# Mixing two groups in one visit, moving the homes of the split rows, and reordering the opening and last turn

**Profiler page.** The page is one execution under the profiler, slowest core; times in us unless marked ns, Lnnn a source line. Parts: engine busy times, 40 slices in busy tenths (PEclk is TensorE's granted clock), DMA queues, the critical chain, the costliest instruction groups (busy, mean ns, idle before and its releaser), DMA issues. The chain is left out here.

```text
span 323.7 us, 8243 instructions
## 1 busy us (share of the span) xinstructions
PE 284.5 (88%) x2225; PEld 204.1 (63%) x2225; DVE 270.4 (84%) x537; ACT 256.8 (79%) x602; POOL 228.7 (71%) x384
## 2 busy tenths in 40 slices
PE   0474829999999999899999989999999899999983
PEld 0374715666767677667676767676767677776652
DVE  3789973999979989888989888979898887898872
ACT  2478786999999788789689969896899698886920
POOL 5307675899888657688589749895897499674920
PEclk9999676999999999799999999999999999999996
DMA  6938170846886457367745662558468657534100
GB/s 182 364 111 200 36 163 0 188 106 190 203 240 190 142 176 219 118 162 184 218 106 150 192 189 76 153 171 215 121 138 202 151 115 189 169 105 96 34 0 32
DMA packets 31377, 48.52 MB, mean 150 GB/s; under 512 B 4080, under 2 KB 11760, under 8 KB 31344
## 3 DMA queue, kind: packets, MB, share of 16 engines
q1 hardware_dynamic: 31344, 48.14, 55.3%
HBM read 44.58 MB, written 3.54 MB: 149 GB/s over the span
## 5 line engine op out<-in xcount | busy, mean ns | idle before, releaser
L686 POOL TENSOR_TENSOR xT<-xT,up_stage 128x512 f32<-128x512 f32 x64 | 89.8, 1404 | 24.9 <-DVE xT L1133 23.1
L675 POOL TENSOR_SCALAR_AFFINE_SELECT damp<-damp 128x256 f32<-128x256 f32 x128 | 65.1, 508 | 37.4 <-ACT damp L810 37.0
L851 ACT ACTIVATE corr<-corr 128x384 f32<-128x384 f32 x128 | 64.8, 517 | 12.8 <-DVE corr L1112 12.8
L1112 DVE SCALAR_TENSOR_TENSOR corr<-damp,S 128x384 f32<-128x384 f32 x128 | 66.6, 547 | 9.9 <-POOL damp L677 4.3
L1448 PE MATMUL H<-x_hi,up_hi 128*128 128x512 f32 (+1 forms) x136 | 62.8, 462 | 9.3 <-ACT xT L866 4.5
L808 ACT ACTIVATE damp<-row_log,key_log 128x256 f32<-128x256 f32 x128 | 64.3, 503 | 3.7 <-POOL key_log L661 1.5
L1101 DVE TENSOR_TENSOR hidden_lo<-xT,hidden_hi 128x512 fp32r<-128x512 f32 x68 | 60.8, 896 | 1.8 <-ACT hidden_hi L842 1.7
L1133 DVE TENSOR_TENSOR xT<-xT,H 128x512 f32<-128x512 f32 x68 | 46.3, 681 | 17.4 <-PE H L1450 12.3
L1450 PE MATMUL H<-x_hi,up_lo 128*128 128x512 f32 (+1 forms) x136 | 54.6, 402 | 0.0
L1449 PE MATMUL H<-x_lo,up_hi 128*128 128x512 f32 (+1 forms) x136 | 54.3, 399 | 0.0
L866 ACT ACTIVATE xT<-H 128x512 f32<-128x512 f32 x68 | 40.2, 591 | 15.1 <-PE H L1450 10.7
(11 more groups left out here) (194 smaller groups left out, 424.5 us busy)
## 6 DMA issues: line engine op xcount, KB each, us to landing
row_log<-logs_dram SPq DMA_DIRECT2D x32, 512.0 KB, 5.6
up_stage<-gates_dram SPq DMA_DIRECT2D x128, 128.0 KB, 4.6
key_query<-planes_dram SPq DMA_DIRECT2D x48, 128.0 KB, 3.5
planes_dram<-planes SPq DMA_DIRECT2D x4, 512.0 KB, 3.7
x<-tokens_in SPq DMA_DIRECT2D x4, 256.0 KB, 4.4
tokens_out<-x SPq DMA_DIRECT2D x4, 256.0 KB, 2.3
up_stage<-up_in SPq DMA_DIRECT2D x2, 384.0 KB, 6.0
corr<-up_in SPq DMA_DIRECT2D x2, 384.0 KB, 7.0
```

The costliest lines, as they stand in the source:

```text
L675: nc.gpsimd.affine_select(out=t[:, 0:3:2, :], in_=t[:, 0:3:2, :], compare_op=ALU.is_ge, fill=outside, base=0, pattern=[[0, 2], [1, P]], ch ...
L686: nc.gpsimd.tensor_tensor(hidden[hidden_slot[k]], hidden[hidden_slot[k]], gate_row[slot][:, :], ALU.mult).then_inc(gated_done.sem, 1)
L851: nc.scalar.activation(corr2[g % 2][:, h, :], corr[g % 2][:, h, :], ACT.Square, scale=0.5).then_inc(squared2.sem, 1)
L1112: nc.vector.scalar_tensor_tensor(out=corr[g % 2][:, h, :], in0=damp[k % T_RING][:, :, :].rearrange("p a b -> p (a b)"), scalar=1.0, in1=S[ ...
```

**Starting point.**

| | before |
|---|---|
| time, median of 3 runs | 322.42 us (321.81 to 325.37) |
| profiled execution, its own time | 325.42 us |
| span of its profile | 323.7 us, mean granted clock 0.959 |
| TensorE matmuls busy | 284.5 us (88%) |
| VectorE busy | 270.4 us (84%) |
| ScalarE busy | 256.8 us (79%) |
| GpSimd busy | 228.7 us (71%) |

**Reference program.**

```python
xn = layernorm(x)
# attention, 16 heads of width 8, window of 128 back
g, v = xn @ Wg.T + bg, xn @ Wv.T + bv
corr = dot(g_i, g_j) / (|g_i| |g_j| + 1e-8)
corr = (corr * mask + 1) / 2
denom = mean_j(corr) + 0.5
fitness = 1 / (denom * sum_i(1 / denom))
attn = softmax(corr * fitness * mask + (1 - mask) * -1e10)
a = (attn @ v) @ Wo.T + bo
# experts: top 4 of 32, capacity 256 each, plus a shared expert
y = sum_e weight * ((silu(xn @ W1[e]) * (xn @ W3[e])) @ W2[e])
z = (silu(xn @ Ws1) * (xn @ Ws3)) @ Ws2
out = x + a + y + z
```

**Modification.** Four things change. In the loop, the mixes of an even group and of the odd one after it get one start time, that of the odd one, and all start times of mixes move from 3.27 to 2.47 (a group is 2.0 later than the last, so group 0 goes from 3.27 to 4.47 and group 1 from 5.27 to 4.47). `hidden_hi0` and `hidden_hi1` take the memory of the first half of `xn` in place of `hidden_lo1` and `hidden_lo2`, which move to its second half. The waits of the first high and low steps follow these homes. The head and the last turn get new orders, of which the beginning and the end are shown.

```diff
@@ -167,8 +167,9 @@
         with ExitStack() as early_ctx:
             xn, genes = (early_ctx.enter_context(nc.sbuf_tensor(name, [P, TILES, D], f32)) for name in ("xn", "genes"))
+        hidden_hi = [sb(f"hidden_hi{i}", [P, CHUNK], f32r) for i in range(2)]
         hidden_lo += [sb(f"hidden_lo{i}", [P, CHUNK], f32r) for i in range(1, 3)]
-        hidden_hi = [sb(f"hidden_hi{i}", [P, CHUNK], f32r) for i in range(3)]
+        hidden_hi.append(sb("hidden_hi2", [P, CHUNK], f32r))
         mixed = stage_flat[:, G_RING * CHUNK:(G_RING + 1) * CHUNK].rearrange("p (a b) -> p a b", a=2)
         squares = xn
@@ -215,8 +216,8 @@
         first_time = {
             "score": (0.31, CHUNK_HEADS // 2),
-            "mix_corr": (3.27, GROUPS),
-            "mix_square": (3.27, GROUPS),
+            "mix_corr": (2.47, GROUPS),
+            "mix_square": (2.47, GROUPS),
             "mix_turn": (6.26, OCTETS),
             "up1": (1.56, PAIRS),
             "up3": (2.03, PAIRS),
@@ -264,6 +265,8 @@
                 at = first + k * spacing
                 if kind == "build" and k == 1:
                     at = 7.68
+                if kind in ("mix_corr", "mix_square"):
+                    at = first + (k | 1) * spacing
                 if kind == "correlate":
                     at = first + k // 2 + 0.1 * (k % 2)
                 at = max(at, 0)
@@ -274,105 +277,104 @@
         steps = [(kind, k, 1 if at < SLOTS_AHEAD else 0) for at, kind, k in timed]
 
         head_order = (
-            "project_values.1.1 piece_rest.3.1 turn_first.0.1 split.4.1 split.5.1 route_a.0.1 gate.0.1 "
-            "build.0.1 square_genes.2.1 square_genes.3.1 score.0.1 project_values.2.1 damp.0.1 damp.1.1 "
-            "bias_turn.0.1 sum_squares.1.1 piece_rest.4.1 split.6.1 project_values.3.1 sum_squares.2.1 "
-            "expose.0.1 sum_squares.3.1 gates_keep.0.1 up3.0.1 damp.2.1 gates_store.0.1 damp.3.1 "
-            "route_b.0.1 window.0.1 window.1.1 split.7.1 keep_values.1.1 window.2.1 rest_roots.0.1 "
-            "gate_rows.0.2 log_rows.0.1 out_bias.0.1 piece_rest.5.1 log_rows.1.1 correlate.0.1 up1.0.1 "
-            "correlate.1.1 gate_rows.0.1 log_rows.2.1 damp.4.1 score.1.1 gate_rows.1.1 route_c.0.1 "
-            "build.1.1 window.3.1 gate_rows.2.1 keep_values.2.1 window.4.1 silu.0.1 split.8.1 "
-            "gate_rows.3.1 up1.1.1 correlate.2.1 piece_rest.6.1 square.0.1 correlate.3.1 keep_values.3.1 "
-            "glu.0.1 score.2.1 square.1.1 up3.1.1 silu.1.1 piece_rest.7.1 damp.5.1 mix_corr.0.1 glu.1.1 "
-            "high.0.1 piece_rest.8.1 up1.2.1 square.2.1 square.3.1 up3.2.1 silu.2.1 low.0.1 window.5.1 "
-            "count_rest.0.1 damp.6.1 correlate.4.1 gate.1.1 damp.7.1 glu.2.1 correlate.5.1 damp.8.1 "
-            "window.6.1 log_rows.3.1 route_d.0.1 split.9.1 score.3.1 window.7.1 gate_rows.4.1 down.0.1 "
...
+            "turn_first.0.1 piece_rest.3.1 bias_turn.0.1 log_rows.0.1 project_values.1.1 split.4.1 "
+            "gate_rows.0.1 sum_squares.1.1 project_values.2.1 gates_keep.0.1 route_a.0.1 build.0.1 "
+            "square_genes.2.1 gates_store.0.1 project_values.3.1 square_genes.3.1 split.5.1 score.0.1 "
+            "damp.0.1 split.6.1 sum_squares.2.1 piece_rest.4.1 damp.1.1 sum_squares.3.1 expose.0.1 "
+            "out_bias.0.1 rest_roots.0.1 up1.0.1 route_b.0.1 window.0.1 gate_rows.1.1 up3.0.1 window.1.1 "
+            "silu.0.1 log_rows.1.1 correlate.0.1 piece_rest.5.1 damp.2.1 up1.1.1 glu.0.1 square.0.1 "
+            "correlate.1.1 up3.1.1 silu.1.1 damp.3.1 piece_rest.6.1 score.1.1 glu.1.1 up1.2.1 split.7.1 "
+            "log_rows.2.1 rest_norms.0.1 split.8.1 gate_rows.2.1 silu.2.1 gate.0.1 window.2.1 damp.4.1 "
+            "up1.3.1 piece_rest.7.1 gate_rows.3.1 square.1.1 up3.2.1 damp.5.1 gate.1.1 gate_rows.0.2 "
+            "high.0.1 correlate.2.1 keep_values.1.1 glu.2.1 window.3.1 damp.6.1 low.0.1 up3.3.1 "
+            "window.4.1 high.1.1 correlate.3.1 piece_rest.8.1 score.2.1 damp.7.1 down.0.1 silu.3.1 "
+            "log_rows.3.1 window.5.1 correlate.4.1 square.2.1 mix_corr.0.1 gate_rows.4.1 gate.2.1 "
+            "square.3.1 correlate.5.1 damp.8.1 glu.3.1 score.3.1 window.6.1 low.1.1 mix_square.0.1 "
+            "high.2.1 window.7.1 damp.9.1 correlate.6.1 up1.4.1 window.8.1 split.9.1 correlate.7.1 "
+            "window.9.1 low.2.1 square.4.1 score.4.1 damp.10.1 up3.4.1 piece_rest.9.1 correlate.8.1 "
...
         last_order = (
...
-            "window.30 up3.15 silu.15 window.31 score.15 square.28 glu.15 up1.16 square.29 correlate.30 "
-            "high.14 gate.15 up3.16 correlate.31 silu.16 sum_keep.2 mix_corr.6 square.30 add_keep.0 "
-            "square.31 low.13 mix_square.6 glu.16 mix_corr.7 low.14 mix_square.7 gate.16 down.12 "
-            "mix_keep.3 high.15 mix_turn.3 down.13 low.15 down.14 high.16 sum_keep.3 denominator.1 low.16 "
-            "fit.1 down.15 weigh.1 down.16 y_keep.0 attend.1 attend_keep.1 add_attended.1 add_keep.1 "
-            "finish.0 finish_keep.0 store.0 ")
...
+            "correlate.27 damp.30 up1.15 glu.14 window.28 square.26 low.12 score.14 high.13 window.29 "
+            "up3.15 square.27 correlate.28 gate.14 silu.15 sum_keep.2 down.11 correlate.29 damp.31 "
+            "attend.0 glu.15 window.30 down.12 attend_keep.0 low.13 square.28 window.31 score.15 "
+            "square.29 mix_corr.6 gate.15 high.14 correlate.30 correlate.31 mix_square.6 square.30 low.14 "
+            "square.31 mix_corr.7 high.15 mix_square.7 low.15 add_attended.0 mix_keep.3 add_keep.0 "
+            "mix_turn.3 up1.16 sum_keep.3 denominator.1 up3.16 silu.16 fit.1 glu.16 down.13 weigh.1 "
+            "gate.16 down.14 down.15 high.16 low.16 attend.1 attend_keep.1 down.16 add_attended.1 "
+            "y_keep.0 add_keep.1 finish.0 finish_keep.0 store.0 ")
@@ -832,9 +834,10 @@
                         expose(1)
                     if kind == "high":
-                        if k == 0 and opening:
+                        if k < 2 and opening:
+                            act.wait_ge(norm2_ready, k + 1)
+                        if k == 2 and opening:
                             act.wait_ge(unit_turned, 1)
-                            act.wait_ge(norm2_ready, CHUNKS)
                         done = glu_done.after(c, 0) if k == 0 else gated_done.after(c, k - 1)
                         act.wait_ge((glu_done if k == 0 else gated_done).sem, done)
                         act.wait_ge(down_done.sem, down_done.after(c, last_use(k, hidden_slot)))
@@ -1093,8 +1096,8 @@
                         route_gates(1)
                     if kind == "low":
-                        if k == 0 and opening:
-                            dve.wait_ge(unit_turned, 1)
+                        if k in (1, 2) and opening:
+                            dve.wait_ge(norm2_ready, k + 2)
                         dve.wait_ge(high_done.sem, high_done.after(c, k))
                         dve.wait_ge(down_done.sem, down_done.after(c, last_use(k, hidden_slot)))
                         slot = hidden_slot[k]
```

**Forecast.** The prediction took TensorE to bound the kernel through the two loop turns. From 322.4 us it took 2.5 (merging), 3.0 (opening) and 0.7 (last turn) and added 0.8 for waits: 317.0 us, range 312.5 to 321.5.

**After the run.** Run time went up by 4.3%.

The changed kernel takes 337.09 us (median of 5 runs, 333.05 to 337.86) against 321.91 us (5 runs, 321.81 to 325.37) of the kernel before: a ratio of 1.0426, 95% interval 1.0386 to 1.0466. It is slower by 15 us, where a gain of 5 us was forecast. The profiled execution after is the fastest of its five (333.05 us) and that of before stands at the slow end of its own (325.42 us), so the two traces differ by 7.6 us of span and show only half of the loss.

A forecast was written before the change was run, and what follows sets the result against it.

The forecast's parts named there:

- Merging saves 0.23 us a pair, 2.5 us in all: Loop mixes: joining two 32-matmul visits (1.43 us each) into one of 64 (2.73 us) saves 0.23 us, for 11 pairs.
- without gaps: Two loop turns: TensorE is busy 19.1 to 20.0 us of every 20, its matmuls following one another.
- Against this, 0.8 us for waits: Loop: 0.8 us taken off the gain for TensorE waiting on squares and correlate 8 waiting for a merged visit.
- the odd group's squares: Loop: the odd group is mixed 0.8 slot sooner, so TensorE may wait for its squares; within the 0.8 us.
- the correlate that waits for the paired visit: Loop: correlate 8 waits for a visit that already needs correlate 7; within the 0.8 us.
- The strongest way to end slower: Each of 12 merged visits stalls TensorE about 0.6 us, opening returns only 1 us: 326 us; slower by over 1%: 0.12.
- The opening gives back 3 us: Opening: earlier output bias and silu, one table load fewer and new homes recover about 3 of 7.3 us of gaps.
- The last turn gains 0.7 us: Last turn: one more 0.7 us block moves into TensorE's four idle times behind the last mix, 3.6 us in all.

**Why the prediction was wrong.**

**The main cause.** In the loop, each of the two sequences of a turn has a gap: TensorE has done the sum over the fits, and VectorE computes the head weights, one step after the other for some 5 us, before TensorE can go on with attend. The mix of group 0 or 4 stood in that gap. The change moved it behind attend, the step that waits for the weights. With those two mixes of a turn moved late alone, and no groups paired, the kernel took 334.5 us, against 321.7 us with every mix of the loop at its old place and the rest of the change kept: 12.8 of the 15.4 us by which the changed kernel (337.1 us) stands above that. The same delay for groups 2 and 6, which don't stand in the gap, gave 322.9 us. The cost has two parts in the trace: TensorE waits 7.3 us before attend in the two turns in place of 2.6, and behind three of these four waits its clock falls to half (granted clock 0.95 over the turns in place of 1.00, some 7 us). That the move of these two mixes costs the time is shown; how the loss divides between idle time and clock is read from the traces, since no run changed one without the other. The other 2.6 us of the pairing lie within the scatter: the intervals of the two ratios, 1.0275 to 1.0415 and 1.0386 to 1.0466, overlap. Mixing only the odd groups early, with the even ones in the gap, cost 7.7 us by itself; there TensorE waited 5.2 us for their squares.

**"Merging saves 0.23 us a pair, 2.5 us in all".** The size of the visit was right where its inputs were ready: 64 matmuls take 2.74 us at the full clock (two of the eight took 3.1 us, with a short wait for the last square). The step that failed is that only the number of visits was costed, and not the place that each had held. A mix visit was taken as 1.43 us of work that counts the same anywhere; in the gap it covered part of the wait for the weights. The loop was read as "without gaps", but its trace already had a wait of 0.4 to 0.8 us before each of the four attends, 2.6 us in all. From a full-array matmul into the mixes the traces show a pitch of 0.33 us in place of 0.23 us, a tenth of a microsecond and not what decided. The Trainium skill, TensorEngine Tiling (Array Packing), Key Properties, says that changing the tiling mode drains TensorE; the traces agree in that an entry costs something.

**"Against this, 0.8 us for waits".** This term stood for all that the new places of the mixes could cost, and it was mis-sized by a factor of about 18: the two turns took 14.7 us more in the traces. The prediction named two risks, the odd group's squares and the correlate that waits for the paired visit. The first was small in the changed kernel: in the two turns it shows only as 0.35 us more in each of two paired visits. The second was seen: VectorE's waits there came to 17.1 us in 8 visits. But with pairing kept and `corr` let go sooner, without waiting for the mix of the squares, they fell to 6.1 us, and the kernel still took 335.1 us. They were mostly a symptom: 13.7 of the 17.1 us stand at the four visits behind the gaps, where TensorE came late to the mix, held up before attend and three times at half clock.

**The strongest way to end slower** was put at 326 us, with TensorE waiting about 0.6 us for the last squares at every paired visit. The direction was right, the mechanism not, and the clock wasn't in it at all. Idle time of TensorE was taken to cost only itself; here 7.3 us of waits came with 13.6 us at half clock, which cost about 7 us more.

**"The opening gives back 3 us".** Its reasons held in the traces. One table load of ScalarE did go (7 loads in place of 8, 1.28 us each). The up block that waits for the output bias started at 36.5 us in place of 42.5; the gap before it is longer (4.12 us in place of 3.35), but it begins 6.8 us sooner. (Before, that block was the second and not the first: one at 38.2 us ran ahead of it.) The first silu came at 38.2 us in place of 47.0. The second gap, of 3.94 us, gave way to three of 1.27, 0.78 and 0.97 us. In nine traces with the new head the opening ended at 132.5 to 135.5 us, and in the one trace of the kernel before at 139.3 us. But that difference is not all gain. In this trace of the kernel before, the clock stood at half for 3.4 us just ahead of the end (133.2 to 136.6 us), and in none of the nine did it there. And with the new orders and homes and no pairing, the two turns took 127.5 us in place of 125.5, so part of the lead was lost again. Over many runs that kernel took 321.7 us against 322.8 us, ratio 0.9966 (0.9931 to 1.0001): about 1 us for the opening and the last turn together, at most 2.2, where 3.7 were counted on. The term was too large in what reaches the end of the kernel; where the lead goes in the loop stays open.

**"The last turn gains 0.7 us".** It took 53.0 to 54.0 us in the nine traces with the new order, in place of 54.4 in the one trace before. That term held, as far as one trace of the kernel before shows it.

**What to carry to other kernels.**

Before a step of the fullest engine is moved, look at what stands around it in order of time: if another engine's chain runs beside it, the step is cover, and moving it costs the wait that it covered and, here, what the clock lost behind that wait. Check which work can stand in such a gap at all: here the score that was tried could not, since it waited for the same engine behind the same chain (the kernel took 336.5 us), and a mix with its inputs ready could. When a wait grows after a change, let go of it alone before calling it the cause: the largest one here, 17 us, was taken down to 6 us and gave back 2 us, no more than the scatter.

**What the runs showed of the hardware.**

Both waits of 2.45 us in the turns of the changed kernel, on a TensorE that was otherwise busy, were followed by half clock. The windows view of the changed kernel around the wait of 2.45 us (TensorE's busy time first, granted clock third from the end):

```profile
186.00:189.00 3.00, 3.00 (x18) 2.33 (x17) 2.58 (x4) 3.00 (x9) 2.38 (x5) 1.00 0.45 122
189.00:192.00 3.00, 0.55 (x4) 0.33 (x4) 2.44 (x6) 0.66 (x2) 1.46 (x3) 1.00 0.76 214
192.00:196.00 4.00, 4.00 (x29) 2.58 (x31) 2.22 (x4) 3.41 (x9) 2.30 (x5) 0.55 0.43 110
196.00:200.00 4.00, 4.00 (x57) 2.49 (x50) 1.02 (x2) 1.02 (x3) 0.57 (x2) 0.59 0.33 97
```

The full clock is 2.4 GHz and half is 1.2. TensorE is busy all through the last two windows and still runs at half clock until 199.3 us, 6.8 us in all, so a short idle time is followed by a much longer slow stretch. It isn't the same each time. In the same trace a wait of 0.96 us was followed by half clock for 3.4 us, another of 1.47 us by none. With attend moved behind one more score, a wait of 2.41 us was followed by no half clock either (granted clock 1.00 from 262 to 268 us):

```profile
264.95 0.84 PE L1365 MATMUL S<-key_query 32*128 32x256 f32 x2 [2.41 <-DVE corr L1115]
```

And in the kernel before the clock fell to half at 133.2 us, behind waits of only 0.27, 0.37 and 0.16 us. So the length of one wait doesn't tell whether the clock falls. The Trainium skill, TensorE: Matmul & The Clock Gate, Part 1, says that the throttled state is the default and that activity releases it; the rows of the changed kernel agree, in that the clock falls behind idle time and returns under steady work. Such a kernel also scatters: the five runs of the changed kernel lie between 333.1 and 337.9 us, the fastest with a clock of 0.955 over the whole span and the two slowest with 0.936 and 0.942.
